# Stage two counts 500 more tiles of edges and gathers 275 groups instead of 375

### Which function is being tuned?

```python
def _mean_agg(h, src, dst, deg_inv):
    return segment_sum(h[src], dst, 12500) * deg_inv[:, None]
def _sage_conv(h, src, dst, deg_inv, W_self, W_neigh, b):
    return h @ W_self + _mean_agg(h, src, dst, deg_inv) @ W_neigh + b
# layer 0
h = relu(_sage_conv(x, src, dst, deg_inv, W_self1, W_neigh1, b1))     # 128 -> 150
x = layernorm(x + _sage_conv(h, src, dst, deg_inv, W_self2, W_neigh2, b2))
# layer 1
ef = relu(edge_attr @ We1 + be1) @ We2 + be2
ef = ef * sigmoid(timestamps @ Wt + bt)
msg = relu(concatenate([x[src], ef]) @ Wn1 + bn1) @ Wn2 + bn2
out = layernorm(x + segment_sum(msg, dst, 12500) + x)
```

### Which lines change?

Stage two has a plan of its own. It loads the 17 stored tables for tiles 0 to 1249 as before, and counts tiles 1250 to 1749 itself in 16 new blocks, so it gathers 275 groups instead of 375. Of the 500 tiles the first 100 are 5 destinations wide and the other 400 are 6 wide; a tile of 6 is built in two units (5 and 1), so there are 900 units, laid over 245 slots. Stored and new blocks take turns in the product. The stored tables go through one buffer, the new ones through two. The first 17 pieces lie flat in the sums, before 9. Stage two has two build buffers (three in stage one), 8 one-hot buffers of keys (10), 10 of low parts (20), gathers up to 8 groups ahead (10), and starts pieces every 4 slots (5); its pieces share two PSUM banks for four. The source indices and relative destinations of stage three are loaded at the start of stage three, before in stage two.

```diff
-COUNTED = 1250
-BLOCKS = 17
-WIDTHS = ((300, 2), (640, 3), (940, 4), (COUNTED, 5))
-COUNTED_BY = 340
-FLAT = 9
-SPACING = 5
+SPACING, SPACING_SECOND = 5, 4
+HOTS_SECOND, LOWS_SECOND, BUILDS_SECOND = 8, 10, 2
-DEPTH_COUNTING, DEPTH = 10, 10
+DEPTH_FIRST, DEPTH_SECOND, DEPTH = 10, 8, 10
+SOON = 25
...
-def make_plan(m):
+def make_plan(m, begin, end, blocks, flat, units_by, widths, spacing, before=None):
...
+    plan.units = []
+    for b in plan.built:
+        for tile in range(plan.block_at[b], plan.block_at[b + 1]):
+            width = next(w for until, w in widths if tile < until)
+            plan.units += [(tile - begin, o, min(width - o, WIDEST), b) for o in range(0, width, WIDEST)]
...
+    plan.product_by = {}
+    if before:
+        ends = [4] + [plan.block_end[b] for b in plan.built]
+        left = list(range(plan.loaded))
+        for j, from_ in enumerate(ends):
+            now = [plan.built[j - 1]] if j else []
+            while left and len(now) < 2 and j < blocks:
+                now.append(left.pop(0))
+            length = (ends[j + 1] - from_) // len(now) - 2 if j < blocks else 7
+            for i, b in enumerate(now):
+                plan.product_by[b] = (from_ + i * (length + 2), length)
...
-    counts = [sb(f"counts{i}", [P, plan.his, P // 2], FP32) for i in range(2)]
+    counts = [sb(f"counts{i}", [P, plan.his, P // 2], FP32) for i in range(3 if plan.loaded else 2)]
...
+            def build_unit(i):
+                u, o, w, b = plan.units[i]
+                columns = w * plan.his
+                pe.wait_ge(key_hot_ready, i + 1)
+                pe.wait_ge(low_hot_ready, u // TILES + 1)
+                wait_for(pe, copied, i - builds + 1)
...
             def product_step(b, hi):
-                n = b * plan.chunks + hi // CHUNK
+                turn = plan.turn_of[b]
+                n = turn * plan.chunks + hi // CHUNK
...
+            def copy_unit(i):
+                u, o, w, b = plan.units[i]
+                column = act.value_load(own_tables.column[0:1, u:u + 1], min_val=0, max_val=plan.clear_of)
+                if i in carries:
+                    act.wait_ge(carried, carries[i])
+                else:
+                    if o == 0:
+                        act.wait_ge(cleared, CLEARS * (b - plan.loaded + 1))
+                    act.wait_ge(built, i + 1)
...
+            for i, part in enumerate(kept):
+                columns = slice(part.start * TILES, part.stop * TILES)
+                sp.dma_start(t.src_idx[:, part].rearrange("p g j -> p (g j)"), d["src_tiles"][:, columns]).then_inc(keep_in[i], 16)
...
+    first = make_plan(m, 0, 1250, 17, 9, 340, ((300, 2), (640, 3), (940, 4), (1250, 5)), SPACING)
+    second = make_plan(m, 1250, 1750, 16, 17, 245, ((1350, 5), (1750, 6)), SPACING_SECOND, first)
```

More of the change, by code:

```diff
@@ L59, in wait_for @@
     eng.wait_ge(sem, count)
-def make_plan(m):
+def make_plan(m, begin, end, blocks, flat, units_by, widths, spacing, before=None):
     plan = Names()
     tiles = m.E // P
-    plan.groups = (tiles - COUNTED) // TILES
-    plan.first_group = COUNTED // TILES
+    plan.begin, plan.end, plan.tiles, plan.flat = begin, end, end - begin, flat
+    plan.groups = (tiles - end) // TILES
+    plan.first_group = end // TILES
     plan.his = m.PIECES * PARTS
     plan.chunks = plan.his // CHUNK
[L76 to L96, removed]
@@ new lines, in make_plan @@
+    assert plan.chunks * CHUNK == plan.his and begin % BODY == 0 and end % BODY == 0 and (tiles - end) % BODY == 0
+    plan.loaded = before.blocks if before else 0
+    plan.blocks = plan.loaded + blocks
+    low, high = (begin / tiles) ** 2, (end / tiles) ** 2
+    edges_of = [round(tiles * sqrt(low + (high - low) * b / blocks)) for b in range(blocks + 1)]
+    plan.block_at = (before.block_at[:-1] if before else []) + edges_of
+    assert plan.block_at[plan.loaded] == begin and plan.block_at[-1] == end
@@ new lines, in make_plan @@
+    plan.built = range(plan.loaded, plan.blocks)
+    plan.units = []
[3 more added lines that the diff above has]
+            plan.units += [(tile - begin, o, min(width - o, WIDEST), b) for o in range(0, width, WIDEST)]
+    plan.widest = max(o + w for _, o, w, _ in plan.units)
+    plan.clear_of = P - plan.widest
+    plan.unit_end = {b: sum(1 for unit in plan.units if unit[3] <= b) for b in plan.built}
@@ new lines, in make_plan, with cost @@
+    plan.sums = flat * PIECE + WIN + RING * PIECE + WIN
+    def cost(unit):
+        _, o, w, b = unit
+        return w * plan.his * 1.75 + (1150 + 44000 / (plan.block_at[b + 1] - plan.block_at[b]) if o == 0 else 600)
+    total, done, plan.slot_of = sum(cost(unit) for unit in plan.units), 0.0, []
+    for unit in plan.units:
+        plan.slot_of.append(int(done / total * units_by))
+        done += cost(unit)
+    plan.block_end = {b: plan.slot_of[plan.unit_end[b] - 1] + 2 for b in plan.built}
@@ new lines, in make_plan @@
+    plan.product_by = {}
[9 more added lines that the diff above has]
+                plan.product_by[b] = (from_ + i * (length + 2), length)
+        assert not left
+    else:
+        for b in plan.built:
+            from_ = plan.block_end[b]
+            plan.product_by[b] = (from_, min(26, plan.block_end[b + 1] - from_ - 2) if b + 1 < plan.blocks else 9)
@@ L115, in make_plan, with third_starts @@
         plan.start[k] = slot
-        slot += SPACING
+        slot += spacing
     plan.slots = plan.start[plan.order[-1]] + PIECE_STEPS
-    plan.third, slot = [], 0
+    assert [k for k in plan.order if k >= flat] == list(range(flat, m.PIECES))
+    assert plan.start[flat] < min(plan.start[flat - 2], plan.start[flat - 1])
+    return plan
+def third_starts(m):
+    starts, slot = [], 0
     for k in range(m.PIECES):
@@ L121, in make_plan @@
         slot = max(slot, last + 2)
-        plan.third.append(slot)
+        starts.append(slot)
         slot += SPACING
-    assert [k for k in plan.order if k >= FLAT] == list(range(FLAT, m.PIECES))
-    assert plan.start[FLAT] < plan.start[FLAT - 2]
-    return plan
+    return starts
 def by_slot(slots, items):
@@ L162, in prepare, with chained, then @@
+def chained(eng, on):
+    done = [0]
+    def then(ins):
+        done[0] += 1
+        ins.then_inc(on, 1)
+        eng.wait_ge(on, done[0])
+    return then
+def prepare(nc, m, d, t, third, dst_words, later_counts, sb, sem):
     head_rows = m.E // ROWS
@@ L207, in sync_last @@
     def sync_last(sp):
-        for loaded, count in ((base_in, 32), (counted_in, 16), (dst_in, 16), (params_in, 16 * 21)):
+        for loaded, count in ((base_in, 32), (dst_in, 16), (params_in, 16 * 21)):
             sp.wait_ge(loaded, count)
@@ L239, in vector @@
         then(nc.vector.tensor_copy(t.fast_base[:], t.fast_base[:].bitcast(I32)))
[L240 to L265, removed]
         dve.wait_ge(iota_spread, 1)
     def vector_checks(dve, total):
-        then = chained(dve, again_chain)
-        then(nc.vector.memset(total[:], 0.0))
+        then = chained(dve, windows_chain)
         dve.wait_ge(dst_in, 16)
@@ L331, in tensor_pieces @@
         pe.wait_ge(params_in, 16 * 21)
-    def tensor_total(pe, p_total, total):
-        nc.tensor.matmul(p_total, total[:], t.ones_col[:], start=True, stop=True).then_inc(total_summed, 1)
-    def vector_again(dve, p_total):
-        dve.wait_ge(total_summed, 1)
-        nc.vector.tensor_scalar(t.again[:], p_total, float(COUNTED * P), None, ALU.not_equal).then_inc(bases_ready, 1)
     begin = Names()
@@ L721, in turn @@
     def turn(n):
-        return (n % 2, n // 2) if fast else (0, n)
+        return (n % slots, n // slots) if fast else (0, n)
     def load_ahead(sp, n, k):
@@ L841, in second_nodes @@
     side.vector_first = lambda dve: None
-    side.load_ahead, side.ahead = load_ahead, 6
+    side.load_ahead, side.ahead = load_ahead, 2
     def sync_alone(sp, n, k, s):
@@ L857, in one_hot, with sum_neighbours @@
         rel.unsqueeze(2).to_broadcast([P, TILES, WIN]), ALU.is_equal)
-def sum_neighbours(nc, m, plan, d, t, table, parts, counting, nodes_step, sb, pb, sem):
-    C = PARTS if counting else 1
-    wide, summed = SPLITS * P + (2 if counting else 0), SPLITS * P + (1 if counting else 0)
+def sum_neighbours(nc, m, plan, d, t, table, parts, first, nodes_step, sb, pb, sem):
+    C = PARTS if first else 1
+    wide, summed = SPLITS * P + 2, SPLITS * P + 1
     last_slot = plan.slots
-    sums = sb("sums", [P, C, SUMS], FP32)
+    sums = sb("sums", [P, C, plan.sums], FP32)
     side = nodes_step(nc, m, d, t, sb, pb, sem)
-    depth = DEPTH_COUNTING if counting else DEPTH
+    depth = DEPTH_FIRST if first else DEPTH_SECOND
+    hots, lows, builds = (HOTS, LOWS, BUILDS) if first else (HOTS_SECOND, LOWS_SECOND, BUILDS_SECOND)
     edges = sb("edges", [P, EDGES_RING, 2, BODY], I32)
@@ L903, in sum_neighbours @@
     for k, b in enumerate(plan.last_block):
-        assert sum(product_by[b]) + 1 <= plan.start[k] + 2
-    if counting:
```

(116 more changed lines are left out.)

460 lines of the change are left out of this document (253 added, 207 removed).

### What does the profiler show before the change?

How to read it: one execution, slowest core, us unless ns; L and a number is a source line. 1 busy time by engine, 2 the same in 40 slices (tenths; PEclk the granted TensorE clock), 3 DMA queues, 4 the chain that set the end, 5 groups by cost and what they waited for, 6 DMA issues and landing times. The chain is left out here.

```text
span 10648.5 us, 114426 instructions
## 1 busy us (share of the span) xinstructions
PE 6164.5 (58%) x31767; PEld 4857.4 (46%) x31767; DVE 3810.3 (36%) x9118; ACT 2663.4 (25%) x3928; POOL 6516.8 (61%) x6882
## 2 busy tenths in 40 slices
PE   3456566666643334444444567666766667676676
PEld 2344444444433333343333455545555555555555
DVE  6766666666520111111111223233333333333333
ACT  3433333333200000000000233333333333333333
POOL 5555556566646666666665566666666666666665
PEclk9855666777756666666665788888888878888888
DMA  2334444555524444444432333333333333333332
GB/s 71 88 98 124 125 141 152 156 163 179 175 93 144 158 135 148 150 152 148 152 102 56 112 109 109 110 110 110 111 111 110 112 111 113 112 113 119 107 122 91
DMA packets 568848, 1305.10 MB, mean 123 GB/s; under 512 B 161231, under 2 KB 374499, under 8 KB 547476
## 3 DMA queue, kind: packets, MB, share of 16 engines
q1 hardware_dynamic: 348209, 846.63, 23.4%
q0 software_dynamic: 220000, 451.00, 15.7%
HBM read 1190.99 MB, written 106.10 MB: 122 GB/s over the span
## 5 line engine op out<-in xcount | busy, mean ns | idle before, releaser
L1465 POOL DMA_INDIRECT messages_rows<-y_d,src_idx x3125 | 2948.0, 943 | 1825.8 <-issue 955.4
L954 POOL DMA_INDIRECT sum_x_rows<-in_x,sum_x_edges x1875 | 1792.3, 956 | 1238.3 <-issue 532.5
L954 POOL DMA_INDIRECT sum_z_rows<-z_d,sum_z_edges x1875 | 1775.2, 947 | 1022.3 <-issue 536.0
L1509 PE MATMUL messages_p_msg<-Wm_e,messages_gated 128*128 128x128 f32 x6250 | 1102.5, 337 | 1046.1 <-DVE messages_gated L1573 941.0
L1509 PEld LDWEIGHTS messages_p_msg<-Wm_e,messages_gated 128*128 128x128 f32 x6250 | 961.7, 238 | 1373.6 <-DVE messages_gated L1573 1068.5
L1040 PE MATMUL sum_z_win<-sum_z_hot,sum_z_rows 128*128 128x64 f32 x3750 | 829.9, 330 | 1073.6 <-DVE sum_z_sums L1170 636.9
L1040 PEld LDWEIGHTS sum_z_win<-sum_z_hot,sum_z_rows 128*128 128x128 f32 x3750 | 894.7, 276 | 1153.3 <-DVE sum_z_sums L1170 677.2
L1568 DVE TENSOR_TENSOR messages_rows<-messages_p_msg,messages_rows 128x640 f32<-128x640 f32 x625 | 515.0, 824 | 2046.0 <-remote 1367.1
L1121 ACT CAST sum_x_counts<-sum_x_build 128x294 f32 (+3 forms) x1250 | 778.3, 623 | 1838.3 <-DVE sum_x_build L1236 1154.4
L1523 PEld LDWEIGHTS messages_win<-messages_hot,messages_rows 128*128 128x128 f32 x6250 | 864.6, 208 | 488.9 <-issue 431.8
L1051 PE MATMUL sum_x_build<-sum_x_key_hot,sum_x_low_hot 128*128 128x294 bf16 (+3 forms) x1250 | 508.3, 407 | 940.3 <-ACT sum_x_counts L1121 547.3
(11 more groups left out here) (175 smaller groups left out, 6820.3 us busy)
## 6 DMA issues: line engine op xcount, KB each, us to landing
messages_when<-in_edge_weight SPq DMA_DIRECT2D x125, 1600.0 KB
sum_x_split<-x_parts_d SPq DMA_DIRECT2D x238, 675.5 KB
sum_z_split<-z_parts_d SPq DMA_DIRECT2D x238, 672.0 KB
messages_attr<-in_edge_attr SPq DMA_DIRECT2D x125, 800.0 KB
counts_d<-sum_x_counts SPq DMA_DIRECT2D x17, 3136.0 KB
sum_z_counts<-counts_d SPq DMA_DIRECT2D x17, 3136.0 KB
messages_rows<-y_d,src_idx POOLq DMA_INDIRECT x3125
sum_x_rows<-in_x,sum_x_edges POOLq DMA_INDIRECT x1875
```

Source lines behind the costliest of these rows:

```text
L954: nc.gpsimd.indirect_dma_start(out=rows[:, s % depth, j, :], out_offset=None, in_=table, in_offset=bass.IndirectOffsetOnAxis(ap=edges[:, b ...
L1465: nc.gpsimd.indirect_dma_start(out=rows[:, g % DEPTH, j, :], out_offset=None, in_=d["y"], in_offset=bass.IndirectOffsetOnAxis(ap=t.src_idx ...
L1509: last = nc.tensor.matmul(msg[:, j * P:(j + 1) * P], gated[:, g % GATEDS, j * P:(j + 1) * P], t.Wm_e[:], start=True, stop=True)
```

### How long did it take before?

| | us |
|---|---|
| median of three runs (10667.98 to 10677.83) | 10677.33 |
| the profiled execution's own time | 10652.36 |
| its span | 10648.5 |
| busy: GpSimd | 6516.8 |
| busy: TensorE matmul | 6164.5 |
| busy: TensorE weight load | 4857.4 |
| busy: VectorE | 3810.3 |
| busy: ScalarE | 2663.4 |
| stage one, by the windows' order of work, about | 0 to 3060 |
| stage two, about | 3060 to 5870 |
| stage three, about | 5870 to 10648 |

### What did the forecast say?

Stage two was taken as paced by gathers and what follows each group; 2,330 us counting slots, 350 us later slots and 30 us starts make 2,710 us, some 90 us less, so 10,590 us for the kernel, between 10,400 and 10,800 us.

### Did it help?

Run time went down by 4.3%.

The changed kernel takes 10,209.5 us (median of four runs, 10,201.53 to 10,236.52), the kernel before 10,672.65 us (median of four as well): a ratio of 0.9572, 95% interval 0.9552 to 0.9592, or 463 us less. The forecast was 10,590 us, with 10,400 to 10,800 us as its range.

What follows compares the result with a forecast made beforehand.

Steps and rivals of the forecast that it cites:

- What bounds stage two before: Stage two: the gathers and what follows each group set the pace, 7.46 us for each of 375 groups.
- What the removed groups are worth: Stage two: gathering 100 groups less is worth up to 746 us.
- What the added work costs: Stage two's counting slots: 9.5 us a slot with the added counting and products, 2,330 us for 245 slots.
- stage one's slot: Starting figure for stage two's counting slots: a slot in stage one takes 8.08 us with 3.7 units of counting.
- narrow units: Stage two's counting: 400 of 900 units are narrow and without a carry, an estimated 1.0 us less a slot.
- a missing tally: Stage two's slots: no tally of groups (0.70 us of VectorE); with the lighter pieces 0.6 us less.
- lighter pieces: Stage two's slots: its pieces are lighter than stage one's; with the missing tally 0.6 us less.
- The term for the matmuls: Stage two's counting slots: 13.2 product matmuls a slot instead of 4.9 add 2.5 to 3.6 us, say 3.0.
- The tail: End of stage two: some 50 slots without counting follow, at about 7 us each, 350 us.
- the starts: Tables placed at stage two's start and indices loaded at stage three's start cost 30 us.
- The other side: Stage two: fewer build buffers, table loads and flips make slots 10.5 us, the kernel 10,830 us; chance of slower 0.33.

### Why was the prediction wrong?

**What bounds stage two before.** The prediction said that the pace is that of the gathers and of what follows each group, 7.46 us a group (7.27 from first to last gather), with TensorE idle for more than half of the time. That holds for the gathers: with 3 of the 5 gathers of each group, and all of TensorE's and VectorE's work kept, the kernel took 9,662.2 us for 10,669.5 us, and a group 4.59 us for 7.27.

**What the removed groups are worth.** The prediction said up to 746 us for 100 groups. At 7.27 us, first to last gather, they are 727 us; measured, with the new counting left out of the changed kernel and its new products cut to a seventh, they brought 646 us (9,893.7 us for 10,539.3 us). The step holds.

**What the added work costs.** This is the step that failed. The prediction took stage one's slot (a slot is one group's turn in the engines' static lists), 8.08 us, as one whose length the counting sets, took 1.6 us off for narrow units, a missing tally and lighter pieces, and put 8.3 more product matmuls on top at 3.0 us, 0.36 us each: 9.5 us a slot. The 245 counting slots of the changed kernel took 2,102 us, 8.6 us each with the start of the stage among them. The term for the matmuls was too large by a factor of about nine: with 1,344 of the new products' matmuls and their loads left out, the changed kernel gained 51 us, 38 ns a matmul (10 to 70 ns with the noise), and 3,375 matmuls given to the kernel before cost it 15 ns each. The likely reason is that most of them ran while TensorE's queue would have stood waiting anyhow; a busy time or a mean duration in a row is not a length of the path. Stage one's rows showed TensorE waiting 940 us before its builds, and the sum filled none of such waits.

**Luck in the sum.** The rest of the sum missed the other way. Eight matmuls at 38 ns are 0.3 us, so without them the measured slot is about 8.3 us, where the sum had 6.5 us (8.08 less 1.6). That 6.5 us lies even below the 7.46 us which the prediction itself read for a group of stage two that counts nothing. The saving that was put down to narrow units is small in the trace: ScalarE copies a unit of one column in 594 ns and one of five in 703 ns, and the mean over all units rose from 623 ns in stage one to 655 ns. So 2.7 us too much and 1.8 us too little a slot partly cancelled. With its matmul term right and the rest as it was, the same sum would have given 6.8 us a slot and a kernel of about 9,930 us, 280 us too fast instead of 380 us too slow. That stage one's slot is set by its counting was not tested by any run.

**The tail.** Some 50 slots after the counting were put at 350 us. They took 230 us (5216 to 5446 us). Of these the last 30 groups' windows took about 191 us, 6.4 us a group, near the 6.25 us of five issues at 1.25 us; the rest is the end of the last pieces.

**The two terms together.** Stage two was forecast at 2,710 us and took 2,331 us from its first gather to stage three's: some 230 us too many for the counting slots, 120 us for the tail, 30 us for the starts (the stage's first gather came 10 us later than before, and stage three took 7 us longer).

**The other side.** The prediction's way to a slower kernel had two build buffers, a ring of three for the loads of the split table and 33 flips make a slot of 10.5 us. The waits are there: TensorE waited 279 us for ScalarE's copies before builds and 155 us for the loads. They did not add up on the path, since units and new products together cost 195 us of the kernel's time. No run gave the third buffer back, so what each of the three costs stays open.

**The main cause of the outcome.** The time of stage two goes with the number of gathers, and the change leaves out 500 of 1,875, 100 groups of 375. GpSimd issues one gather of 128 rows every 1.25 us (944 ns and 0.30 us between two), so 6.25 us of a group's 7.27 us are issue, and two gathers fewer in each group brought 2.7 us. With the new counting and six sevenths of the new products' matmuls left out, the changed kernel took 9,893.7 us where the kernel before took 10,539.3 us: 646 us less. The work that comes in for it, on engines idle for more than half of the time, took back only 195 us: 143.5 us for the 900 units and about 51 us for the products. The 51 us, and with them the 451 us that are left, use the changed kernel's time carried over to the chip of these runs; where it was measured, the gain is 463 us. In the trace the same reads: 100 groups of 7.27 us are 727 us less, and the other 275 became 1.01 us longer (8.28 for 7.27), 278 us, which leaves 449 us. The units made most of that 1.01 us: on the chip of these runs a group took 7.44 us with neither units nor new products and 8.04 us with the units alone.

**Clock and contention.** TensorE's mean granted clock rose from 0.61 to 0.76 in the stage's counting part. That was not the cause: with the new work left out of the changed kernel the clock was 0.63 and the kernel 646 us faster than the kernel before. Nor did the clock carry time by itself: 3,375 matmuls added to the kernel before, which nothing reads, brought it to 0.72 and the kernel became 49 us slower, and with the kernel before's products in stage two cut to a seventh it fell to 0.50, and the kernel was 24 us faster. The Trainium skill, "TensorE: Matmul & The Clock Gate", Part 1, says that the clock is throttled by default and that activity releases it. The trace agrees with the direction, 0.50, 0.61 and 0.72 with TensorE busy for 1,034, 1,106 and 1,733 us of the stage. DMA traffic rose from 136 GB/s over stage two to 225 GB/s in the counting part of the changed one, without lengthening a gather's issue (a median of 944 ns in both).

**The constant issue.** The median issue of a gather took 944 ns in every run, with 85 to 225 GB/s on the DMA engines. The Trainium skill, "DMA: Bandwidth & Descriptors", section "SWDGE vs HWDGE vs iDMA", says that for a DMA issued from GpSimd a program on that engine computes the descriptors. The constant 944 ns on GpSimd, whatever the DMA engines carried, is in line with it.

### What carries over to other kernels?

Before a cost is added to a slot, ask what paces the slot, and don't add the busy times of different engines. Here the gathers' issue, 1.25 us each in every run, set the floor, and work moved to engines idle for more than half of the time cost 15 to 40 ns a matmul in place of the 360 ns that the sum had. The longest chain alone would not have been enough either: it leaves the slot at 7.3 us, and it became 8.3 us though no engine was full. A sum should also be held against what is known without it: a slot with counting can't well be shorter than one without. The gain of such a move shrinks as the idle time fills: half of it brought 299 us, the other half 152 us. And leaving out part of the suspected pacemaker's work, with all the rest kept, settles in one run what the waits in a profile only suggest.

### What did the runs show of the hardware that was not expected?

In parts of stage two of the kernel before, TensorE's instructions start at steps of 0.70 us, with no wait named. The timeline of that engine (start, us, and the idle time before it):

```profile
4184.42 0.53 PE L1064 MATMUL sum_z_p_prod<-sum_z_split,sum_z_counts 128*128 128x384 bf16 x1
4184.74 0.31 PE L1040 MATMUL sum_z_win<-sum_z_hot,sum_z_rows 128*128 128x64 f32 x1
4186.75 0.26 PE L1040 MATMUL sum_z_win<-sum_z_hot,sum_z_rows 128*128 128x64 f32 x1 [1.70 <-issue]
4188.84 0.48 PE L1064 MATMUL sum_z_p_prod<-sum_z_split,sum_z_counts 128*128 128x384 bf16 x1 [1.83 <-issue]
4190.27 0.45 PE L1040 MATMUL sum_z_win<-sum_z_hot,sum_z_rows 128*128 128x64 f32 x1 [0.95 <-issue]
4192.35 0.26 PE L1040 MATMUL sum_z_win<-sum_z_hot,sum_z_rows 128*128 128x64 f32 x1 [1.63 <-issue]
```

The first two are 0.32 us apart, the later ones 1.4 to 2.1 us, two or three steps of 0.70 us (the weight loads between them fall on the same steps). A window's sum that comes late holds back the buffer of rows that GpSimd waits for. In the timeline of GpSimd in the same kernel a group's gathers start after 4.46 us of waiting, some 30 us after these stretches:

```profile
4216.46 0.94 POOL L954 DMA_INDIRECT sum_z_rows<-z_d,sum_z_edges  x1 [0.30 <-issue]
4217.71 0.94 POOL L954 DMA_INDIRECT sum_z_rows<-z_d,sum_z_edges  x1 [0.30 <-issue]
4223.11 0.94 POOL L954 DMA_INDIRECT sum_z_rows<-z_d,sum_z_edges  x1 [4.46 <-DMA x_parts_d<-sum_x_split]
```

The DMA named there belongs to stage one and can't be the cause; the wait in the code is for the windows of an earlier group. The record of that semaphore bears it out: 99 of the 104 such waits of stage two end within a microsecond after one of its recorded updates (here 4222.50 us; not all updates are on record). These waits make the 1.0 us by which a group exceeds its five issues: they are 380 us over 375 groups.

The steps of 0.70 us are not what they consist of. Steps of 0.70, 1.40 or 2.10 us between two matmuls' starts number 66 in stage two of the kernel before, 296 with 3,375 matmuls added and 5 with the products cut to a seventh, while GpSimd's time beyond 1.25 us a gather is 385, 409 and 373 us. What makes the windows late, with their rows long in place, and what the steps are was not settled. It is worth at most 1.0 us times 375 groups.
